# Attention: the mask of the first scores' bank written by ScalarE, a power in pieces, and the first keys by two queues

**Trace summary.** How to read it: one execution, slowest core, us unless ns; L and a number is a source line. 1 busy time by engine, 2 the same in 40 slices (tenths; PEclk the granted TensorE clock), 3 DMA queues, 4 the chain that set the end, 5 groups by cost and what they waited for, 6 DMA issues and landing times.

```text
span 959.1 us, 19770 instructions
## 1 busy us (share of the span) xinstructions
PE 901.4 (94%) x5355; PEld 702.4 (73%) x5355; DVE 779.4 (81%) x1753; ACT 530.2 (55%) x878; POOL 568.9 (59%) x668
## 2 busy tenths in 40 slices
PE   3788779999999999999999999999999999999998
PEld 2566557777776777777777777777778778878886
DVE  5886868989889987988788788788788788888664
ACT  0344435655555557665565555555556556656554
POOL 6123555555545567766666667667657657657665
PEclk9999889999999999999999999999999999999999
DMA  9100223333333333333334434434434434434441
GB/s 349 73 0 1 42 35 51 48 50 47 50 46 46 48 48 77 110 111 129 131 111 126 131 112 130 130 108 132 130 107 135 129 104 136 134 98 143 137 130 58
DMA packets 65592, 93.76 MB, mean 98 GB/s; under 512 B 11088, under 2 KB 30672, under 8 KB 65264
## 3 DMA queue, kind: packets, MB, share of 16 engines
q1 hardware_dynamic: 65520, 92.99, 35.7%
HBM read 77.15 MB, written 3.15 MB: 84 GB/s over the span
## 4 chain that ended last, share of the span: by engine, by line
PE 62%; DVE 18%; issue 8%; POOL 5%; ACT 4%; DVEq 1%; DMA 1%; POOLq 0%; SPq 0%; ACTq 0%
DVE BUF L1760 5%; PE PS L830 4%; PE PS L831 4%; PE PS L832 4%; PE PS L990 4%; PE PT L832 4%; PE PT L830 4%; PE PT L831 4%; PE PB L1231 4%; PE PB L1232 4%; PE PB L1234 4%; PE PT L1013 3%; PE PB L1028 3%; PE PT L1015 2%; DVE BUF L1768 2%
## 5 line engine op out<-in xcount | busy, mean ns | idle before, releaser
L1760 DVE TENSOR_TENSOR BUF<-PS,CWB 128x512 f32<-128x512 f32 x256 | 175.1, 684 | 80.6 <-ACT PS L763 61.7
L763 ACT ACTIVATE PS<-PS 128x512 f32<-128x512 f32 x256 | 149.1, 582 | 92.7 <-PE PS L832 91.2
L1435 DVE TENSOR_REDUCE MX<-PS 128x2 f32<-128x512 f32 (+1 forms) x192 | 129.7, 685 | 19.0 <-PE PS L992 8.4
L1768 DVE TENSOR_TENSOR BUF<-BUF,PT 128x512 f32<-128x512 f32 x192 | 132.0, 688 | 9.8
L552 POOL TENSOR_TENSOR WL<-BUF,WH 128x512 fp32r<-128x512 f32 x64 | 82.9, 1295 | 62.8 <-ACT WH L773 62.5
L552 POOL TENSOR_TENSOR PRX<-BUF,PRX 128x512 fp32r<-128x512 f32 x64 | 82.9, 1296 | 51.7 <-ACT PRX L773 51.3
L830 PE MATMUL PS<-YHI,GUH 128*128 (+1 forms) x264 | 104.6, 396 | 7.7 <-DVE BUF L1768 7.3
L552 POOL TENSOR_TENSOR HID<-VP,HID 128x512 fp32r<-128x512 f32 x64 | 82.7, 1292 | 44.5 <-ACT HID L773 44.3
L671 ACT ACTIVATE BUF<-PT 128x1536 f32<-128x1536 f32 x64 | 92.9, 1452 | 27.6 <-PE PT L1015 27.3
L552 POOL TENSOR_TENSOR PRY<-BUF,PRY 128x512 fp32r<-128x512 f32 x64 | 83.0, 1297 | 36.8 <-ACT PRY L773 36.7
L831 PE MATMUL PS<-YLO,GUH 128*128 (+1 forms) x264 | 103.6, 392 | 0.0
(11 more groups left out here) (371 smaller groups left out, 2279.5 us busy)
## 6 DMA issues: line engine op xcount, KB each, us to landing
CWB<-CWD SPq DMA_DIRECT2D x512, 128.0 KB, 2.8
YLO<-HL SPq DMA_DIRECT2D x96, 48.0 KB
YLO<-YHI SPq DMA_DIRECT2D x96, 48.0 KB
GUW<-gu SPq DMA_DIRECT2D x1, 4224.0 KB, 16.0
WD<-wd SPq DMA_DIRECT2D x1, 2112.0 KB, 21.3
X<-x SPq DMA_DIRECT2D x4, 512.0 KB, 5.8
out<-X SPq DMA_DIRECT2D x8, 256.0 KB, 2.8
YHI<-HL SPq DMA_DIRECT2D x32, 48.0 KB
```

Of the source, the lines that this page charges most:

```text
L763: s.activation(EG[u % 3], EG[u % 3], ACT.Silu).then_inc(e_silu, 1)
L1435: v.tensor_reduce(MX[:, col:col + 512 // k], PS[:, bank * 512:(bank + 1) * 512].rearrange("p (j k) -> p j k", k=k), AX.X, ALU.max).then_in ...
L1760: v.tensor_tensor(SIL[u % 2], EG[u % 3], CW[u % SLOTS], ALU.mult).then_inc(e_act, 1)
L1768: v.tensor_tensor(PRF[u % 4], SIL[u % 2], EU[u % 3], ALU.mult).then_inc(e_prod, 1)
```

**Starting point.**

- time, median of 3 runs: 962.07 us (960.92 to 962.35)
- profiled execution, its own time: 960.82 us
- its span in the trace: 959.1 us, granted clock 0.992
- PE busy: 901.4 us, 94%
- VectorE (DVE) busy: 779.4 us, 81%
- GpSimd (POOL) busy: 568.9 us, 59%
- ScalarE (ACT) busy: 530.2 us, 55%

**Reference program.**

```python
def _L1_attn_ref(x, Wq, Wk, Wv, Wo):      # x is layernorm of the stream
    q = split_heads(x @ Wq) + pos[None, None]
    k = split_heads(x @ Wk) + pos[None, None]
    v = split_heads(x @ Wv)
    scores = jnp.einsum('bhqd,bhkd->bhqk', q, k) * DIM_K ** (-0.5)
    causal_mask = jnp.triu(jnp.ones((S, S), dtype=bool), k=1)
    m_inf = -jnp.finfo(scores.dtype).max
    scores = jnp.where(causal_mask[None, None], m_inf, scores)
    attn = jax.nn.softmax(scores, axis=-1)
    out = jnp.einsum('bhqk,bhkd->bhqd', attn, v)
    out = out.transpose(0, 2, 1, 3).reshape(B, S, E)
    return out @ Wo
```

**Patch.** ScalarE writes the mask into the first bank of PS for every group but the very first, and PE adds the scores onto it with one matmul (start=False) in place of two. Each mask is written behind an exponential, one copy by ScalarE waiting for the maxima of the bank's former content. The power for tiles 8 to 31 is split into three pieces of 8, in sequence 0 behind the clearing of groups 1, 2 and 3, and VectorE waits for all pieces where it first normalises with them, not at the start of the loop. Of the four transfers of the first group's keys, two are issued by ScalarE.

```diff
--- before.py
+++ after.py
@@ -207,6 +207,7 @@
             sem(n) for n in ("qk_mm", "qk_pos", "qk_hi", "qk_lo", "s_mm", "s_max", "m_neg", "m_tr", "q_shift"))
         st_mm, prob, masked, pv_mm, u_cp, u_tr, u_rec, o_norm = (
             sem(n) for n in ("st_mm", "prob", "masked", "pv_mm", "u_cp", "u_tr", "u_rec", "o_norm"))
+        first_mask = sem("first_mask")
         o_tr, o_cp, o_mm, x3_done = (sem(n) for n in ("o_tr", "o_cp", "o_mm", "x3_done"))
 
         c_var, c_rs, c_rstd, c_norm, c_tr, c_hi, c_lo = (
@@ -251,6 +252,11 @@
         RSM = [VP[:, 32 * t:32 * t + 65 * (B - 1) + 1:65] for t in range(2)]
         CST = [COLS[:, n * B:(n + 1) * B] for n in range(3)]
         XV = X[:, :].rearrange("p (t d) -> p t d", d=D)
+
+        def spread_head(gr, j, par):
+            return (KQ[gr][32 * j + 8:32 * j + 32, :].bitcast(F32)
+                    .rearrange("p (n c) -> p n c", c=256)[:, j:5:4 - j, :],
+                    HL[par][32 * gr + 8 * j:32 * gr + 8 * j + 8, :].bitcast(F32))
 
         def x_bank(b):
 
@@ -340,10 +346,8 @@
                         sp.wait_ge(k_set, 5 * (gr + 1))
                     else:
                         sp.wait_ge(st_mm, GROUPS * (b - 1) + gr + 1)
-                    for j in range(4):
-                        sp.dma_start(KQ[gr][32 * j + 8:32 * j + 32, :].bitcast(F32)
-                                     .rearrange("p (n c) -> p n c", c=256)[:, j:5:4 - j, :],
-                                     HL[par][32 * gr + 8 * j:32 * gr + 8 * j + 8, :].bitcast(F32)).then_inc(km[gr], 16)
+                    for j in range(2 if begins(b) and gr == 0 else 4):
+                        sp.dma_start(*spread_head(gr, j, par)).then_inc(km[gr], 16)
 
             spread(0, 0)
             with sp.Fori(0, B // 2 - 1) as k:
@@ -494,6 +498,8 @@
                     if gr == 1:
                         pool.wait_ge(gu_split, 3 * b + 3)
                     causal_select(b, gr)
+                    if begins(b) and gr > 0:
+                        rstd_tiles(gr + 1, 2, slice(8 * gr, 8 * gr + 8))
                     if gr == 0:
                         round_experts(b * 512, 512)
                     elif gr < 3:
@@ -530,7 +536,6 @@
             clear_keys(3, 8)
             rstd_tiles(1, 2, slice(4, 8))
             sequence(0, 0, False)
-            rstd_tiles(2, 2, slice(8, TILES))
             pool.wait_ge(ld_bias, 16)
             with pool.Fori(0, EXPLICIT // 2) as k:
                 sequence(2 * k + 1, 1, False)
@@ -669,6 +674,11 @@
                 if not begins(b) or gr >= 2:
                     act.wait_ge(pv_mm, n - 1)
                 s.activation(PR[gr % 2], PT[:, :], ACT.Exp, scale=SCALE).then_inc(prob, 1)
+
+            def mask_first(n):
+                act.wait_ge(s_max, 3 * n - 2)
+                s.activation(PS[:, 0:512].rearrange("p (j k) -> p j k", k=128),
+                             causal.unsqueeze(1).broadcast_to([P, 4, 128]), ACT.Copy).then_inc(first_mask, 1)
 
             def sequence(b, par, first, last):
                 for gr in range(GROUPS):
@@ -704,6 +714,8 @@
                     if last and gr == 3:
                         s.activation(YLO[:, 0:CHUNK], FL, ACT.Copy).then_inc(f_rows, 1)
                     exps(b, gr)
+                    if not last or gr < 2:
+                        mask_first(b * GROUPS + gr + 2)
                     if isinstance(b, int) and b == B - 2:
                         down_round(gr)
                     if last and gr > 0:
@@ -733,7 +745,14 @@
             act.wait_ge(v_set, 3)
             values(0, 0)
             tanh_out(7)
+            act.wait_ge(qk_hi, 2)
+            act.wait_ge(qk_lo, 2)
+            act.wait_ge(k_set, 5)
+            for j in (2, 3):
+                act.dma_start(*spread_head(0, j, 0)).then_inc(km[0], 16)
             split_sequence(1)
+            act.wait_ge(ld_cb, 16)
+            mask_first(1)
             sequence(0, 0, True, False)
             act.wait_ge(ld_wd, 16)
             with act.Fori(0, EXPLICIT // 2) as k:
@@ -969,10 +988,13 @@
             def scores_first(b, gr):
                 n = b * GROUPS + gr
                 pe.wait_ge(km[gr], 64 * (b + 1))
-                if not begins(b) or gr > 0:
-                    pe.wait_ge(s_max, 3 * n - 2)
                 keys = KM[gr].rearrange("p (j k) -> p j k", k=256)
                 dst = PS[:, 0:512].rearrange("p (j k) -> p j k", k=128)
+                if not begins(b) or gr > 0:
+                    pe.wait_ge(first_mask, n)
+                    mm(dst, QS[gr][:, 0:128], keys[:, :, 0:128], start=False, stop=True, skip_group_check=True
+                       ).then_inc(s_mm, 1)
+                    return
                 mm(dst, QS[gr][:, 0:128], keys[:, :, 0:128], start=True, stop=True, skip_group_check=True)
                 mm(dst, ident_bf, causal.unsqueeze(1).broadcast_to([P, 4, 128]), start=False, stop=True,
                    skip_group_check=True).then_inc(s_mm, 1)
@@ -1404,6 +1426,8 @@
             def norm_sequence(b):
                 if not begins(b):
                     dve.wait_ge(t_tr, b)
+                if not (isinstance(b, int) and b < 4):
+                    dve.wait_ge(t_rstd, 5)
                 for t in range(2):
                     at = 2 * b + t
                     v.tensor_scalar(OH2[:, t * 128:(t + 1) * 128], X[:, bass.ds(at * D, D)], MV[:, bass.ds(at, 1)],
@@ -1742,7 +1766,6 @@
             negate_maxima(0, 0)
             dve.wait_ge(t_rstd, 2)
             sequence(0, 0, True, False)
-            dve.wait_ge(t_rstd, 3)
             with dve.Fori(0, EXPLICIT // 2) as k:
                 sequence(2 * k + 1, 1, False, False)
                 sequence(2 * k + 2, 0, False, False)
```

**Estimate beforehand.** PE was taken as the bound engine, its matmul chain setting attention's pace. From 962 us: +120 waiting, -14.5 mask matmuls, -8 power, -1 keys, -4 VectorE slack gave 1054.5, so about 1055 us; range 1036 to 1073.

**Effect.** Run time went up by 16.8%.

| | before | after |
|---|---|---|
| time, median | 961.87 us (960.92 to 962.35) | 1123.61 us (1119.87 to 1124.26) |
| profiled execution: its own time, span | 960.82, 959.1 us | 1119.87, 1118.2 us |
| granted clock, mean over the span | 0.992 | 0.934 |
| PE busy | 901.4 us, 94% | 957.3 us, 86% |
| VectorE (DVE) busy | 779.4 us, 81% | 778.4 us, 70% |

Both medians are of four runs. The ratio is 1.1675, with a 95% interval of 1.1647 to 1.1703: 162 us slower, where the forecast was 93 us slower (1055 us) with a range up to 1073 us. PE is busy for 56 us more, though it has 63 matmuls fewer to do.

What follows compares the result with a forecast made beforehand.

Steps and rivals of the forecast that it cites:

- PE would wait out the exponential and the copy: In attention, groups 2 to 63: PE stands 1.93 us before each group's first scores, about 120 us more.
- VectorE's slack: A longer period gives VectorE, nearly full before, some slack: 4 us back.
- a lower clock needn't be counted: A lower clock for the less busy PE is left out of the sum and only widens the range upward.
- taking out the mask's matmul saves 14.5 us: In steady attention, the mask matmul of the first scores' bank costs 0.23 us; 63 groups lose it, 14.5 us less.
- the power in pieces brings 8 us: Splitting the 24-column power on POOL removes PE's 6.16 us stall and the slower matmuls after it: 8 us back.
- The keys by two queues: Issuing the keys by two queues gives at most 1 us.
- The other side: ScalarE's order ends the mask copy before PE wants the bank: pure gain, about 940 us; chance of faster 0.05.

**Why the prediction was right in direction and wrong in size.**

The main cause of the measured 162 us: ScalarE writes each mask behind an exponential that starts only when PE is done with a group, so PE stands for 1.9 us in every group; and behind more than half of these waits its clock is at half for some 3.4 us. Put ahead of the exponential, the same copy gives 951.2 us instead of 1123.6.

The steps of the loss are read from the starts of the first scores, from the first group's to the last's. Each row adds one thing to the row above it; the last column has the terms of the forecast that answer to it.

| kernel | first to last group, us | step measured | forecast |
|---|---|---|---|
| before | 266.98 | | |
| power in pieces, first keys by two queues | 259.64 | -7.3 | -8 - 1 |
| and the mask by ScalarE, its copy ahead of the exponential | 261.11 | +1.5 | -14.5 |
| the copy behind the exponential, PE kept at work in the wait by repeated transposes | 381.89 | +120.8 | +120 - 4 |
| the whole change: the same without the repeated transposes | 428.73 | +46.8 | 0 |

**That PE would wait out the exponential and the copy, about 120 us: right.** The forecast had 1.93 us for each of 62 groups. The waits are 1.79 to 1.89 us long in nearly all groups, the trace puts 117.7 us in all down to the mask copy, and with only that order turned round, the loss was gone. PE's idle time in attention rose by 106.3 us, from 12.0 to 118.3, because 11.4 us of other waits went; that this is so near to the forecast's 120 less 13 is in part luck, as its 4 us for VectorE's slack did not show.

**That a lower clock needn't be counted: wrong, and this is the step that failed.** The forecast named the clock, left it out of the sum, and let it widen the range by only 18 us. The granted clock in attention fell from 0.98 to 0.84. It falls to 0.50, 1.2 GHz, around the end of 35 of the 59 waits from 138 us on, and the matmuls there take up to twice as long: PE's busy time in attention rose by 55.0 us, with 63 matmuls fewer. With PE kept at work through the wait by repeated transposes, the clock in the steady stretch stood at 1.00, and the kernel took 1077.8 us (one run), 45.9 us less, with the wait for the mask as it was. In attention it was 46.8 us, of the 69 us by which the forecast was too low; it is a lower bound, because in that kernel too the clock was at half until 132.75 us. The profile before had a warning: behind its one stall, of 6.2 us, the clock was at 0.50 and the scores' matmul took 0.78 us where it takes 0.48 us elsewhere. The Trainium skill, on the page "TensorE: Matmul & The Clock Gate", section "HAM oscillation — how this bites in real kernels", describes a kernel whose PE waits once in every tile and starts every tile cold. This trace agrees in part: with waits of 1.9 us in a round of about 6.8 us, the penalty again falls on the work behind the wait, but behind 35 waits of 59 and not behind every one.

**That taking out the mask's matmul saves 14.5 us: wrong, and it is 16 us of the miss.** The price of the matmul was nearly right: from a group's first scores to its later matmuls the starts come 0.21 us closer without it, where the forecast had 0.23. But 0.08 us of this is lost again ahead of the first scores, which start 0.25 us behind the turning of U instead of 0.16; no run here says why. So three groups of four gain 0.12 to 0.14 us. In the remaining one even the early copy costs 0.40 us, because ScalarE has the split of queries and keys ahead of it. The idea, mended, is worth nothing here: 951.2 us against 949.1 us with the mask left on PE.

**That the power in pieces brings 8 us: right in kind.** Together with the keys it made the kernel 12.7 us faster (ratio 0.9867, 0.985 to 0.9883). 7.3 us of it lie in attention, near the forecast: a stall of 6.2 us and the matmuls at half clock behind it. About 3 us of the rest lie behind attention in the profiled executions, without a cause found. **The keys by two queues, at most 1 us: right**, they brought nothing that lasts; the sixth group's first scores start at 125.46 us with and without.

**That VectorE's slack gives 4 us back: not seen.** In the kernel before, eight sequences, the eighth to the fifteenth, take 7.1 us more than eight steady ones of 16.17 us. In the kernel with repeated transposes, whose round is longer and whose clock is full there, the same eight take 8.4 us more than eight of its steady ones.

**The other side, 940 us if the copy's order hid it one group earlier:** the order did not, and 940 us was too low even for the kernel in which it does, which took 951.2.

**What to carry to other kernels.**

Before work moves to an engine with slack, ask at which place in that engine's order it will stand, and when what stands ahead of it can start: a copy of 0.6 us behind an exponential that depends on the busiest engine's last matmul costs that engine 1.9 us, ahead of it 0 to 0.4. Price a wait that returns in every round twice, once for the standing and once for the half clock that can follow it; here the standing cost 118 us and the half clock at least 47. And don't count a removed matmul as saved time before its replacement has a place: the 0.21 us it freed was down to some 0.13 in three groups of four and turned into a loss of 0.40 in the remaining one, where the copy came late.

**What the runs showed that was not expected.**

- Waits of only 1.9 us, one in a round of some 6.8 us in which PE otherwise works, hold the mean granted clock at 0.84. It is a mixture: behind 35 of 59 waits the clock was at 0.50 for some 3.4 us, which cost about 1.4 us each, and behind the other 24 it stayed full. The fall came between 0.3 us before the wait's end and 0.8 us after it, so most of the wait itself passed at full clock. Waits of about 0.3 us in a round of 5.9 us, in the kernel with repeated transposes, left it at 1.00.
- fp32 transposes that PE repeats into the same bank, between its other work, were enough to keep its clock: 16 of them in each wait took 1.93 us and the kernel got 45.9 us faster.
- A power on GpSimd took 1.04 us for 4 columns, 1.67 us for 8 and 4.20 us for 24: about 0.16 us a column, and some 0.4 us to start, an estimate from these three.
